# Graph convolutions and the last pass: scatters in pairs, a norm's offset as ReLU bias, one product fewer

**Profiler page.** The page is one execution under the profiler, slowest core; times in us unless marked ns, Lnnn a source line. Parts: engine busy times, 40 slices in busy tenths (PEclk is TensorE's granted clock), DMA queues, the critical chain, the costliest instruction groups (busy, mean ns, idle before and its releaser), DMA issues. The chain is left out here.

```text
span 4465.0 us, 51955 instructions
## 1 busy us (share of the span) xinstructions
PE 2963.0 (66%) x14556; PEld 1983.4 (44%) x14556; DVE 2876.0 (64%) x5759; ACT 1505.4 (34%) x2642; POOL 2839.4 (64%) x3177
## 2 busy tenths in 40 slices
PE   5775444444444888888755555655677777776799
PEld 4553222222224666666544444444644444443533
DVE  8988666666654666667454545544377787777354
ACT  4541111111113666666433333333233343333200
POOL 7757888888874333333278777777777777777000
PEclk9887767776767999989855555555877787777899
DMA  5542222222223543453222222222744444454799
GB/s 169 203 155 18 19 19 19 19 19 19 19 17 117 187 174 129 163 186 134 83 40 35 36 36 35 36 37 36 277 104 118 118 127 116 114 168 128 279 421 385
DMA packets 238863, 503.96 MB, mean 113 GB/s; under 512 B 146192, under 2 KB 146704, under 8 KB 204944
## 3 DMA queue, kind: packets, MB, share of 16 engines
q1 hardware_dynamic: 87400, 438.00, 25.8%
q0 software_dynamic: 150528, 64.35, 15.2%
q10 hardware_dynamic: 808, 0.17, 0.0%
HBM read 308.52 MB, written 193.83 MB: 113 GB/s over the span
## 5 line engine op out<-in xcount | busy, mean ns | idle before, releaser
L627 POOL DMA_INDIRECT agg_tab<-v_buf,to_i x392 | 653.6, 1667 | 211.2 <-issue 147.5
L543 POOL DMA_INDIRECT y_tab<-v_buf,to_i x392 | 637.0, 1625 | 180.8 <-issue 126.5
L1288 PE MATMUL bank<-blk,e_buf 128*64 128x512 f32 x784 | 284.5, 890 | 534.3 <-DVE e_buf L788 534.3
L1050 ACT ACTIVATE v_buf<-bank 128x256 f32<-128x256 f32 (+1 forms) x296 | 134.4, 455 | 1201.7 <-DMA agg_tab<-v_buf,to_i 513.2
L537 POOL DMA_INDIRECT area<-in_x,end_i x392 | 431.8, 1102 | 120.6 <-issue 113.9
L620 POOL DMA_INDIRECT area<-agg_tab,end_i x392 | 421.0, 1074 | 121.5 <-issue 118.4
L620 POOL DMA_INDIRECT area<-x_tab,end_i x392 | 393.9, 1005 | 130.2 <-issue 111.5
L806 DVE TENSOR_REDUCE m_stat<-area 128x8 f32<-128x512 f32 x400 | 266.0, 681 | 296.1 <-ACT area L1118 287.2
L1250 PE MATMUL bank<-ident,area 128*128 128x128 f32 x2000 | 291.8, 298 | 187.2 <-DVE area L813 187.1
L1288 PEld LDWEIGHTS bank<-blk,e_buf 128*64 128x64 f32 x784 | 86.1, 201 | 697.9 <-issue 638.1
L578 POOL TENSOR_SCALAR m_stat<-m_stat 128x32 f32<-128x32 f32 (+1 forms) x400 | 95.8, 240 | 467.8 <-DVE m_stat L806 399.3
(11 more groups left out here) (197 smaller groups left out, 6432.2 us busy)
## 6 DMA issues: line engine op xcount, KB each, us to landing
agg_tab<-wide SPq DMA_DIRECT2D x52, 992.0 KB, 12.0
area<-y_tab SPq DMA_DIRECT2D x48, 1024.0 KB, 7.5
y_tab<-wide SPq DMA_DIRECT2D x24, 1024.0 KB, 4.2
area<-in_x SPq DMA_DIRECT2D x24, 1024.0 KB, 8.2
x_tab<-area SPq DMA_DIRECT2D x24, 1024.0 KB, 4.3
blk<-agg_tab SPq DMA_DIRECT2D x24, 1024.0 KB, 7.3
blk<-x_tab SPq DMA_DIRECT2D x48, 512.0 KB, 3.6
blk<-agg_tab SPq DMA_DIRECT2D x48, 512.0 KB
```

The source lines that it names most:

```text
L543: g.indirect_dma_start(out=y_tab[:, :], out_offset=bass.IndirectOffsetOnAxis(ap=to_i[:, e, t:t + 1], axis=0), in_=vals[:, t // GT % 2, t % ...
L627: g.indirect_dma_start(out=agg_tab[i][:, :], out_offset=bass.IndirectOffsetOnAxis(ap=to_i[:, 0, t:t + 1], axis=0), in_=vals[:, (i * EG + t ...
L1288: last = t_.matmul(psum[2 + h][e * D:(e + 1) * D, 0:4 * P], hw[:, b, 2 * h + k, 1 - e, :], a_same[h][:, 2 * e + k, :], start=k == 0, stop= ...
```

**Old kernel.**

- Time, median of 3 runs: 4455.2 us (4453.67 to 4465.34)
- Profiled execution: own time / span: 4467.42 us / 4465.0 us
- Busy share PE / VectorE (DVE) / ScalarE (ACT) / GpSimd (POOL): 66% / 64% / 34% / 64%
- First convolution, about: 2250 to 3130 us
- Second convolution, about: 3250 to 4150 us
- Second norm's statistics, about: 4151 to 4228 us
- Last pass, about: 4228 to 4465 us

**Task.**

```python
def _cgconv(x, edge_index, edge_attr, Wf, bf, Ws, bs, gamma, beta):
    src, dst = (edge_index[0], edge_index[1])
    z = jnp.concatenate([x[dst], x[src], edge_attr], axis=-1)
    m = jax.nn.sigmoid(z @ Wf + bf) * jax.nn.softplus(z @ Ws + bs)
    agg = jax.ops.segment_sum(m, dst, num_segments=x.shape[0])
    mu = jnp.mean(agg, axis=0)
    var = jnp.var(agg, axis=0)
    agg = (agg - mu) * jax.lax.rsqrt(var + BN_EPS) * gamma + beta
    return agg + x
...
h = jnp.maximum(_layernorm(x, axis=-1), 0.0)
h1 = jax.nn.relu(_cgconv(h, ..., Wf1, bf1, Ws1, bs1, gamma1, beta1))
x = x + jax.nn.relu(_cgconv(h1, ..., Wf2, bf2, Ws2, bs2, gamma2, beta2))
```

**Patch.** A pair's two scatters are issued one right after the other, and the gathers of both columns follow. In the second convolution the first norm's offset is no longer added by VectorE before the transposes; a column that holds it is made once and given to ScalarE's ReLU as its bias. In the last pass VectorE adds `l_r` to the scaled `l_a2`, and TensorE has one product by the identity left besides the offset row. Blocks 0 to 3, 22 and 23 of the aggregate stay on the chip from the statistics: 0 to 3 are loaded into `l_a2` and 22 and 23 stay in their slots. With this, the first eight loads of the second statistics pass wait for no earlier block.

```diff
@@ gpsimd, both convolutions
                     c_scatter(i, t)
+                    if t % 2 == 0:
+                        continue
                     upto = first + (t + 1) * (len(ahead) - first) // (ECOL - 16)
                     for t_, e in ahead[left:upto]:
                         c_gather(i, t_, e)
@@ vector, second convolution
                 if i:
                     dve.wait_ge(S["bn_done"], 1)
+                    row_step.begin(0)
+                    row_step(v.tensor_tensor(out=off_sq[:, :, :], in0=ident[:, :].rearrange("p (h d) -> p h d", h=2),
+                                             in1=bn_s[:, 0, 1, :].unsqueeze(1).to_broadcast([128, 2, D]), op=ALU.mult))
+                    v.tensor_reduce(out=off_col[:, :], in_=off_sq[:, :, :].rearrange("p h d -> p (h d)"), axis=AX.X,
+                                    op=ALU.add).then_inc(S["off_ready"], 1)
+                    row_step.phase()
...
-                        step(v.tensor_tensor(out=sq[:, b], in0=xc[:, b], in1=h_in[:, hb], op=ALU.add))
                         wait(dve, S["c_ht"], c - 1)
-                        v.tensor_tensor(out=pair(hw[:, b]), in0=cols(sq[:, b]),
-                                        in1=bn_s[0:P, 0, 1, :].unsqueeze(1).to_broadcast([P, GC, D]),
+                        v.tensor_tensor(out=pair(hw[:, b]), in0=cols(xc[:, b]), in1=cols(h_in[:, hb]),
                                         op=ALU.add).then_inc(S["c_hw"], 1)
@@ scalar, second convolution
+                        a.activation(zt[:, 0:Q * P], psum[2][:, 0:Q * P], ACT.Relu, bias=off_col[:, 0:1])\
+                            .then_inc(S["c_zt"], 1)
@@ sync, statistics and last pass
-                    if m >= 4:
+                    if m >= (8 if i else 4):
                         sp.wait_ge(S["d_used"], n - 3)
                         sp.wait_ge(S["d_sq"], n - i - 3)
-                    if i == 1 and m < 2:
+                    if i == 1 and m in (4, 5):
                         sp.wait_ge(S["r_sum"], 2 * NU)
-                    load_block(sp, d_slot[m % 4], agg_tab[i], m, S[f"d_in{m % 4}"])
+                    load_block(sp, d_tile(i, m), agg_tab[i], m, d_loaded(i, m)[0])
...
-                    load_last(m, tab, tiles)
+                    if tab is not agg_tab[1] or a2_tile(m) is tiles[m % 4]:
+                        load_last(m, tab, tiles)
...
-            for m in range(4):
-                load_last(m, agg_tab[1], l_a2)
@@ vector, last pass
-                v.tensor_tensor(out=cols(l_a2[m % 4]), in0=cols(l_a2[m % 4]),
+                v.tensor_tensor(out=cols(a2_tile(m)), in0=cols(a2_tile(m)),
                                 in1=bn_s[:, 1, 0, :].unsqueeze(1).to_broadcast([128, BLK, D]),
-                                op=ALU.mult).then_inc(S["f_p"], 1)
+                                op=ALU.mult).then_inc(S["f_mul"], 1)
+                dve.wait_ge(S["f_mul"], m + 1)
+                v.tensor_tensor(out=a2_tile(m), in0=a2_tile(m), in1=l_r[m % 4], op=ALU.add).then_inc(S["f_p"], 1)
                 if m:
                     f_result(m - 1)
@@ tensor, last pass
-                    t_.matmul(bank[:, :], ident[:, :], l_r[m % 4][:, part], start=False, stop=False)
                     pe.wait_ge(S["f_p"], m + 1)
-                    t_.matmul(bank[:, :], ident[:, :], l_a2[m % 4][:, part], start=False, stop=True)\
+                    t_.matmul(bank[:, :], ident[:, :], a2_tile(m)[:, part], start=False, stop=True)\
                         .then_inc(S["f_sum"], 1)
```

More of the change, by code:

```diff
@@ L282, in gnn_kernel @@
         bn_s = sb("bn_s", [128, 2, 2, D])
+        off_sq = sb("off_sq", [128, 2, D])
+        off_col = sb("off_col", [128, 1])
         psum = [ctx.enter_context(nc.psum_tensor(f"bank{k}", [128, 512], F32)) for k in range(8)]
@@ L294, in gnn_kernel @@
             c_v c_vals c_scattered dve_back d_in0 d_in1 d_in2 d_in3 loads_conv d_used d_sq d_acc d_red
-            bn_ready bn_sum bn_done
+            bn_ready bn_sum bn_done off_ready
             r_x0 r_x1 r_a0 r_a1 r_xc r_sq r_ss r_h r_p r_sum r_out r_stored r_row r_step row_step
-            f_in0 f_in1 f_in2 f_in3 f_p f_sum f_out f_stored0 f_stored1""".split()
+            f_in0 f_in1 f_in2 f_in3 d_first0 d_first1 d_first2 d_first3 f_mul f_p f_sum f_out f_stored0 f_stored1""".split()
         S = {name: sem(name) for name in names}
@@ L345, in gnn_kernel, with d_loaded, d_tile, a2_tile @@
         for n in range(2 * NB):
-            d_loads[n // NB][n % NB] = sum(landed(0, k % NB) for k in range(n + 1) if k % NB % 4 == n % NB % 4)
+            d_loads[n // NB][n % NB] = sum(landed(0, k % NB) for k in range(n + 1)
+                                           if k % NB % 4 == n % NB % 4 and not NB <= k < NB + 4)
+        def d_loaded(i, m):
+            return (S[f"d_first{m}"], 16) if i and m < 4 else (S[f"d_in{m % 4}"], d_loads[i][m])
+        def d_tile(i, m):
+            return l_a2[m] if i and m < 4 else d_slot[m % 4]
+        def a2_tile(m):
+            return d_slot[m % 4] if m in (NB - 3, NB - 2) else l_a2[m % 4]
+        def f_loads(m):
+            fetched = [3 - (k < 4 or k in (NB - 3, NB - 2)) for k in range(m % 4, m + 1, 4)]
+            return 16 * sum(fetched) + (48 if m == NB - 1 else 0)
+        assert (NB - 3) % 4 == 2
         D_PE = 20
@@ L1020, in _ @@
             for m in range(NB):
-                dve.wait_ge(S[f"f_in{m % 4}"], 48 * (m // 4 + 1) + (48 if m == NB - 1 else 0))
-                v.tensor_tensor(out=cols(l_a2[m % 4]), in0=cols(l_a2[m % 4]),
+                if m < 4 or m in (NB - 3, NB - 2):
+                    dve.wait_ge(*d_loaded(1, m))
+                dve.wait_ge(S[f"f_in{m % 4}"], f_loads(m))
+                v.tensor_tensor(out=cols(a2_tile(m)), in0=cols(a2_tile(m)),
                                 in1=bn_s[:, 1, 0, :].unsqueeze(1).to_broadcast([128, BLK, D]),
-                                op=ALU.mult).then_inc(S["f_p"], 1)
+                                op=ALU.mult).then_inc(S["f_mul"], 1)
+                dve.wait_ge(S["f_mul"], m + 1)
+                v.tensor_tensor(out=a2_tile(m), in0=a2_tile(m), in1=l_r[m % 4], op=ALU.add).then_inc(S["f_p"], 1)
                 if m:
@@ L1155, in c_slots @@
                     copy(e_at[:, b, :, 0:2], at_s[:, bass.ds(GT * n, GT), :]).then_inc(S["c_slots"], 1)
+                if i:
+                    act.wait_ge(S["off_ready"], 1)
                 c_slots(0, flip)
@@ L1171, in c_body @@
                     wait(act, S["c_z"], c)
-                    a.activation(zt[:, 0:Q * P], psum[2][:, 0:Q * P], ACT.Relu).then_inc(S["c_zt"], 1)
+                    if i == 0:
+                        a.activation(zt[:, 0:Q * P], psum[2][:, 0:Q * P], ACT.Relu).then_inc(S["c_zt"], 1)
+                    else:
+                        a.activation(zt[:, 0:Q * P], psum[2][:, 0:Q * P], ACT.Relu, bias=off_col[:, 0:1])\
+                            .then_inc(S["c_zt"], 1)
                     if i and past(n, 1) and (not isinstance(n, int) or n - 1 < NU):
@@ L1223, in _ @@
                     n = i * (NB - 1) + m
-                    act.wait_ge(S[f"d_in{m % 4}"], d_loads[i][m])
+                    act.wait_ge(*d_loaded(i, m))
                     wait(act, S["d_acc"], n - 1)
-                    a.activation(d_squares[n % 2], d_slot[m % 4][:, D_PE * D:], ACT.Square).then_inc(S["d_sq"], 1)
+                    a.activation(d_squares[n % 2], d_tile(i, m)[:, D_PE * D:], ACT.Square).then_inc(S["d_sq"], 1)
         @block.tensor
@@ L1423, in _ @@
                 for m in range(NB):
-                    pe.wait_ge(S[f"d_in{m % 4}"], d_loads[i][m])
+                    pe.wait_ge(*d_loaded(i, m))
                     pairs = (D_PE if m < NB - 1 else LASTC) // 2
                     for j in range(pairs):
-                        pair_ = d_slot[m % 4][:, j * 128:(j + 1) * 128]
+                        pair_ = d_tile(i, m)[:, j * 128:(j + 1) * 128]
                         last = t_.matmul(psum[0][:, 0:128], pair_, pair_, start=m == 0 and j == 0,
@@ L1441, in _ @@
             for m in range(NB):
-                pe.wait_ge(S[f"f_in{m % 4}"], 48 * (m // 4 + 1) + (48 if m == NB - 1 else 0))
                 for q in range(Q):
```

**Outcome.** Change in run time: -1.1%.

The kernel takes 4412.7 us, the kernel before 4457.7 us in the same session: a ratio of 0.9889, with a 95% interval of 0.9871 to 0.9908. That is 45 us less, where 49 were forecast.

A forecast was written before the change was run, and what follows sets the result against it. GpSimd was taken to set the pace of the convolutions and the DMA engines that of the last pass; -8 - 32 + 1 - 5 - 4 - 1 = -49 us gave 4406 us, between 4375 and 4440.

The forecast's parts named there:

- The largest term: Second convolution: the new scatter order was to cover 32 of the 51.9 us GpSimd waits for scatters to land.
- Dropping one addition per group of VectorE gives nothing directly, since GpSimd sets the pace: Second convolution: no direct gain from the dropped addition; two small operations ahead of it cost about 1 us.
- the last pass's products lie below the limit: Last pass: TensorE loses 114.4 us of L1448 and stays under the DMA's 9.8 us a block.
- What moves is the wait, most of the landing time should be covered: Both convolutions: four gathers (about 5 us) instead of two cover landings, 8 of 11.9 us and 32 of 51.9 us.
- The feared way to the other side: Back-to-back scatters queue, second issue grows 0.9 us in 196 pairs, 176 us more, about 4580 us; slower given 0.06.
- The first convolution, 8 us forecast: First convolution: 8 of the 11.9 us of GpSimd's wait for scatters to land should be covered.
- The last pass and its statistics, 10 us forecast (5, 4 and 1): Last pass: 5 us from 2.1 MB fewer loads, about 4 us shorter tail; second statistics pass may gain 1 us.
- the DMA engines stay full: Last pass: DMA remains the limit at 427 GB/s, 9.8 us a block; VectorE 7.3 us and TensorE stay under.
- the terms 8, 31 (32 less 1) and 10 us: Gains by stage: first convolution 8, second 32 less 1 for small operations, last pass and statistics 5, 4 and 1.

**Why the forecast total held, and where its steps failed.**

The forecast was 4406 us, and the kernel takes 4412.7 us: 45 us less measured against 49 forecast, inside the range, but not for the reasons given. The largest term came out by luck: 32 us were put on the order of the scatters in the second convolution, which alone made the kernel no faster. The main cause of the measured gain is that **two nearly equal limits of the second convolution were relieved together**: GpSimd's wait for landed scatters, and a ring between VectorE and TensorE. That stage fell from 928.5 to 884.1 us, 44 of the 57.5 us between the two traces.

- **"Dropping one addition per group of VectorE gives nothing directly, since GpSimd sets the pace": this step failed.** GpSimd did set the pace in many groups, but in others the messages came late. With the scatters in pairs alone the second convolution took 925.2 us and the whole kernel as long as before (ratio 0.9996): GpSimd's wait for landings fell from 51.9 to 9.5 us and a wait of 56.8 us for the values to scatter, the group's messages, came in its place. With the offset as a bias alone the stage took 906.1 us and the kernel 15.8 us less, with both 884.1 us. So in these traces the pairs bring no more than 3 us to this stage without the bias and 22 us with it. That the last pass's products lie below the limit was right; that the convolution's additions do was not.
- **Why the addition counts.** It stands between the products that end one group and the transposes that begin the next: VectorE's comparison waits for those products, the additions follow, and TensorE's in-order queue of about 16.5 us begins only then. With the scatters in pairs alone one such group took 19.2 us, and the comparison waited so in 23 of 49 groups. The addition taken out lasts 680 ns, 31 us in all; with the old order of the scatters the bias brought 17 to 22 us in this stage (906.1 us, against 922.7 and 928.5 in two traces without it). The page showed VectorE 64% busy, and its idle time hid this: in the second convolution it waited 55.2 us for the products of the messages.
- **What shows it.** With the scatters in pairs, leaving one of TensorE's products out of the ring brought the stage to 881.5 us and the kernel to 4408.6 us, with both additions kept and VectorE as busy as before (696 against 698 us). Its wait for the products of the messages fell from 88.6 to 2.9 us. So neither VectorE's whole load nor the addition as such held the stage, but the length of the ring. Cutting 48 us of another VectorE operation changed nothing (932.6 us for the stage, ratio 0.9994), but shows little, as 50.0 us of waiting for ScalarE's squares came in their place.
- **"What moves is the wait, most of the landing time should be covered": right as a mechanism.** In the second convolution the wait that the profile names fell from 51.9 to 11.6 us, where 32 us were forecast. With the gathers moved the other way, between the two scatters, the kernel took 318 us more. The Trainium skill, page "DMA: Bandwidth & Descriptors", section "Anatomy of one DMA — SWDGE (gpsimd) path", says that the semaphore is updated only once the write is confirmed in its target, slowest in HBM, and that a fixed 2 us comes mostly from this. The trace agrees: with the gathers between the two scatters nothing is left between a scatter and the wait for its landing, and the next scatter began 2.3 to 4.3 us after the end of the issue, 2.39 us in the median, with about 0.30 us of it the gap that stands ahead of every scatter.
- **The feared way to the other side did not come.** A pair's second issue was to grow by 0.9 us, 176 us in all; the scatters took 1622 ns in the mean before and 1630 ns after in the first convolution, 1712 and 1741 ns in the second, 7 us more in all.
- **The first convolution, 8 us forecast, measured 12.4.** Only 5 us of it are the wait for landings (11.9 to 7.0 us). Another 9 us came from the gathers' own time (1008 to 980 ns each, 352 of them), which the forecast did not count.
- **The pairs alone, 12.5 us less in the first convolution, yet no faster.** In the medians those 12 us don't show. The trace is of an execution of 4447.7 us, 11 us below that kernel's median; that the others lose the difference in the ring of the second convolution is likely (the same order with the cut VectorE operation took 932.6 us there, in an execution of 4455.6 us) but not shown.
- **The last pass and its statistics, 10 us forecast (5, 4 and 1), measured 6.1.** That the DMA engines stay full was right: share 1.01 and 427 GB/s on both sides, and the bytes fell from 89.9 to 87.8 MB, about 5 us. The tail from VectorE's last scaling to the end fell by 3.3 us (16.9 to 13.6). The term left out was the start: two operations of 2.29 us on block 1 stand ahead of block 0's results, and TensorE's products of block 0 all ran at 2.08 us a pair, so the first store leaves 17.8 us after the norm's offset instead of 15.6, and the DMA engines fill up 2 us later. The statistics gained 1.4 us.

So the terms 8, 31 (32 less 1) and 10 us stand against 12.4, 44.4 and 6.1 us in the traces, and the sum of 49 against 45 us between the medians, since the two executions traced lie 13 us further apart than those. A total that holds is no proof of its terms: only the parts run alone showed that the largest term had been put on one edit where it took two.

**What to carry to other kernels.**

When an engine is busy or issuing almost all the time, look also at who it waits for when it does wait, and at the second limit: here two limits lay so close that relieving one alone gave 0 and the other alone 16 us, where both together, with 5 us from the last pass, gave 45. Before you call an instruction free because its engine is idle a third of the time, follow the chain of waits through one period: an operation between the end of one engine's queue and its next start costs time in every period that this ring holds, whatever its engine's load (here 17 to 22 of its 31 us). Work that must be issued anyway belongs between an asynchronous write and the wait for it.

**What the runs showed of the hardware.**

TensorE lost the 114.4 us of one product in the last pass, but its busy time from its start (4228 us before, 4172 us after) to the end fell only from 228.5 to 189.2 us. The granted clock had been 1.00 there and TensorE busy 50 of 50 us; with gaps of VectorE's making between the blocks it was 0.71 to 0.78, and the product left takes 874 ns in the mean where the two took 654 and 601. A pair of them takes 1.12 us at the full clock (2.4 GHz) and 2.08 us at the lower level (1.2 GHz). Here it cost nothing but a slower start, since the DMA engines held the pass. In the second convolution the same lower level makes the ring long: with the scatters in pairs alone, a group in which VectorE waited for TensorE ran its pairs of products at 2.0 us.

The 16 DMA engines moved 427 GB/s in the last pass with loads and stores together, in both kernels. The Trainium skill, page "DMA: Bandwidth & Descriptors", section "Specifications", gives 435 GB/s as the ceiling on the SBUF side; the trace agrees within 2%.

The order of the indirect DMAs changes how long their issue takes: in the first convolution a gather took 1008 ns in the mean with the old order and 980 ns with the new one (why, no run isolates). Scatters are slower in the second convolution (1.71 to 1.74 us) than in the first (1.62 to 1.63 us), where no unit loads and stores run beside them; that these are the reason no run isolates.

With the gathers put between a pair's two scatters, the next scatter began 2.3 us or more after the end of the issue of the one it waits for, 2.39 us in the median. Part of such a wait can stand in the profile as "issue": in that kernel 301.3 us of "issue" and 242.7 us of named landing stood ahead of the scatters, where the kernel before had 147.5 and 63.7 us.
